# A CIN tower on one core: two more units split into three passes, and loads, gathers and copies put elsewhere in the round

## The chip, the core and the metric

The kernel runs on one core of a Trainium2 chip. Its time is the device time in microseconds (us) of one execution; the profile holds one such execution, taken by the hardware profiler. TensorE is PE in the profile (PEld: its weight load), VectorE is DVE, ScalarE is ACT, GpSimd is POOL, SyncE is SP.

## What is computed

```python
e = stack([tbl_f[ids[:, f]] for f in range(39)])            # 1024 x 39 x 16, fp32, gathered rows
h = x = e
for W, b in ((W0, b0), (W1, b1), (W2, b2)):                 # 128 outputs each
    z = einsum('bfd,bgd->bfgd', x, h)                       # 39*39, 39*64, 39*64 products
    cur = relu(einsum('bfgd,fgl->bld', z, W.reshape(39, -1, 128)) + b)
    h, direct = cur[:, :64], cur[:, 64:]                    # the last layer is direct whole
z = concat(directs, 1).sum(-1)                              # 1024 x 256
y = relu(relu(concat(z, dense_ctx) @ W_top1 + b) @ W_top2 + b) @ W_top3
```

## The kernel before

The 1024 x 16 columns (sample, d) are cut into 32 steps of 512 columns; one batch of 128 samples gives four steps. A round `r` runs 24 units in a fixed order: units 0 to 9 are layer 1 of step r+1, units 10 to 19 layer 2 of step r, units 20 to 23 layer 0 of step r+3. Rounds -3 to -1 fill this pipeline, rounds 1 to 24 are a hardware loop of eight rounds run three times, the rest is written out to round 31.

A unit is one tile z of products (128 rows, 2 x 512 columns) and its contraction with the weights:

- **DVE** multiplies x (from SBUF) by h (from PSUM) into a ring of eight z tiles (`pair`, L528; layer 0: L570).
- A unit of kind F is contracted as it is, in full fp32: two matmuls (L815), each two records in the trace.
- Units of the kinds G and D are split: ACT copies z to a rounded zh (L660), z minus zh goes to zl, and PE runs six one-pass matmuls: zh with the weights' low part (L824), zh with the high part (L825), zl with the high part (L832). For kind G the subtraction runs on POOL (L291), for kind D on DVE (L581). Rings: eight zh, four zl.

The string `KINDS` gives the kind of each unit: nine G (0, 2, 5, 7, 11, 13, 16, 18, 21), two D (4, 14), thirteen F. Each engine's program is written out in the order of units and waits for semaphores; there is no scheduler. What an engine does beside the units is hung on a unit's number in its `round_`:

- PE transposes the gathered rows of step r+3 into `xk` after unit 1 (`turn`, L804), four small matmuls.
- ACT copies `xk` to `xc` after its copy of unit 2 (`copy_xc`, L683; it waits for the transposes), reads out layer 2 of the round before at unit 0 (`take2`) and once in four rounds spreads a newly gathered batch (`copy_emb`, L675, at unit 0; such rounds are r = 1, 5, 9, ...). The read-outs `take0` and `take1` (L687) stand at units 11 to 17 and 20 to 23.
- SP, each round: writes xc to the DRAM tensor xT (L346), waits for it, loads xs from it (eleven DMAs, L354, for layer 0 of this round), then xq and xr (L366, L360, fourteen DMAs, for layer 1 of the next round).
- POOL gathers the 39 table rows of a batch by indirect DMAs (`gather`, L280), spread over four rounds, 9 or 10 a round, in rounds 1 to 24. Batches 0 and 1, 78 gathers, come before its first subtraction.
- DVE does the D subtraction of a unit two units late (`LAG_SUB = 2`), and the sums over d (L585) at units 3 and 13.

Ahead of round 0 POOL is busy with gathers, so split units of rounds below 0 are all done on DVE (`kind`):

```python
def kind(r, u):
    k = KINDS[u]
    return "D" if k == "G" and r < 0 else k
```

The sums of layers 1 and 2 use two PSUM banks in turn (`curM[r % 2]` and `curM[(r + 1) % 2]`).

Of the kernel before, what the change touches and what calls it, by code (L numbers as in the profile page):

```python
# [13 lines left out]
P = 128  # L14
B, F, D, L = 1024, 39, 16, 128
H = L // 2
# [16 lines left out]

KINDS = "GFGFDGFGFF" + "FGFGDFGFGF" + "FGFF"
UNITS = len(KINDS)
A_END, C_END = 10, 20
FIRST, LAST = -3, STEPS - 1
LOOP = 8  # L40
LOOPED = (1, 25)
NZ, NH, NL = 8, 4, 4
LAG_SUB = 2


def present(r, u):
# [5 lines left out]


def kind(r, u):
    k = KINDS[u]
    return "D" if k == "G" and r < 0 else k


ORDER = [(r, u) for r in range(FIRST, LAST + 1) for u in range(UNITS) if present(r, u)]
# [42 lines left out]
SPLIT_RUNS = [runs([u for u in PAIRED if (u < A_END) == (w == 0) and KINDS[u] != "F"]) for w in range(2)]  # L102
FULL_RUNS = [runs([u for u in PAIRED if (u < A_END) == (w == 0) and KINDS[u] == "F"]) for w in range(2)]
FIRST_FIELDS = 32


def cin_tower(nc, dense, ids, tables, w_top1, b_top1, w_top2, b_top2, w_top3, w0, w1, w2, b0, b1, b2, out):
# [4 lines left out]
    with ExitStack() as ctx:  # L112
# [141 lines left out]
        block = ctx.enter_context(nc.Block())  # L254

        def l0_bank(s):
            return curM[0] if s == 1 else curY

        def xk_bank(s):
            return {1: h2[:, 0:N], 2: h2[:, N:2 * N]}.get(s, xk[:, :])  # L260
# [13 lines left out]
        @block.gpsimd  # L274
        def _(pool):
            def load_ids(b, slot):
                pool.dma_start(idx[slot][:, :], ids[bass.ds(b * P, P), :]).then_inc(idx_loaded[slot], 16)

            def gather(f, slot, done):
                nc.gpsimd.indirect_dma_start(  # L280
                    out=emb[slot][:, f * D:(f + 1) * D], out_offset=None, in_=tables[f],
                    in_offset=bass.IndirectOffsetOnAxis(ap=idx[slot][:, f:f + 1].bitcast(U32), axis=0),
                ).then_inc(done, 16)

            def subtract(r, u, j):
                n = split_rows(u)
                before = ring_before(r, u, NL)
                if before is not None:
                    pool.wait_ge(z_used, NUM[before] + 1 + ZU * j)
                pool.wait_ge(hi_ready, SNUM[r, u] + 1 + SU * j)  # L290
                nc.gpsimd.tensor_tensor(zl[0:n, SNUM[r, u] % NL, :], z[0:n, z_slot(r, u), :],  # L291
                                        zh[0:n, SNUM[r, u] % NH, :], ALU.subtract).then_inc(lo_pool, 1)

            def round_(r, j=0):

                b = (r + 7) // 4
                part = (r + 7) % 4
                gathers = list(range(F * part // 4, F * (part + 1) // 4)) if 1 <= r <= 24 else []
                if gathers and r == 1:
                    pool.wait_ge(gathered_first, 16 * FIRST_FIELDS)  # L300
                    pool.wait_ge(gathered[0], 16 * (F - FIRST_FIELDS) + 16 * F * j)
                    load_ids(2 + 2 * j, 0)
                if gathers and part == 0:
                    pool.wait_ge(turned, 4 * (b - 1) + 8 * j)
                    pool.nop(nofuse=True)
                spread = [u for u in range(UNITS) if present(r, u)]
                f = 0
                for n, u in enumerate(spread):
                    if kind(r, u) == "G":
                        subtract(r, u, j)  # L310
                    if gathers and n == 2 and part == 0:
# [12 lines left out]
            nc.gpsimd.memset(ident[:], 1.0).then_inc(ident_zeroed, 1)  # L324
            pool.wait_ge(ident_zeroed, 1)
            nc.gpsimd.affine_select(out=ident[:], in_=ident[:], compare_op=ALU.is_equal, fill=0.0, base=0,
                                    pattern=[[-1, P]], channel_multiplier=1).then_inc(ident_ready, 1)
            pool.wait_ge(first_idx_loaded[0], 16)
            for f in range(F):
                gather(f, 0, gathered_first if f < FIRST_FIELDS else gathered[0])  # L330
            pool.wait_ge(first_idx_loaded[1], 16)
            for f in range(F):
                gather(f, 1, gathered[1])
            round_(0)
            with pool.Fori(0, 3) as j:
# [7 lines left out]
        def _(sp):  # L343
# [24 lines left out]

            def round_(r, j=0):
                t = r + 3  # L370
                if t < STEPS:
                    sp.wait_ge(xc_copied, t + 1 + LOOP * j)
                    sp.nop(nofuse=True)
                    write_x(t + LOOP * j, t % 2)
                    sp.wait_ge(xT_written[t % 2], 32 * (t // 2 + 1) + 16 * LOOP * j)
                    sp.nop(nofuse=True)
                    for p in range(4):
                        sp.wait_ge(z_ready, NUM[r - 1, C_END + p] + 1 + ZU * j)
                        sp.nop(nofuse=True)
                        load_xs(t + LOOP * j, p)  # L380
                t = r + 2
                if t < STEPS:
                    sp.wait_ge(z_ready, NUM[r, A_END] + 1 + ZU * j)
                    sp.nop(nofuse=True)
                    load_xq(t + LOOP * j, t % 2)
                    for k in range(3):
                        sp.wait_ge(z_ready, NUM[r, A_END + 3 * k + 3] + 1 + ZU * j)
                        sp.nop(nofuse=True)
                        load_xr(t + LOOP * j, t % 2, k)


            sp.dma_start(idx[0][:, :], ids[0:P, :]).then_inc(first_idx_loaded[0], 16)
# [84 lines left out]
        def _(dve):  # L477
# [126 lines left out]
            def round_(r, j=0):  # L604
                behind = []
                for u in range(UNITS):
# [9 lines left out]
                        sum_direct(r, j)  # L616
                    if u == 13 and r >= 1:
                        sum_last(r - 1, j)
                    if NUM[r, u] >= LAG_SUB:
                        lo = ORDER[NUM[r, u] - LAG_SUB]  # L620
                        if kind(*lo) == "D":
                            subtract(*lo, j)

            for r in range(FIRST, 1):
# [12 lines left out]
        def _(act):  # L637
# [71 lines left out]
            def take1(r, i, j):  # L709
                s = r + 1  # L710
                if i == 0:
                    act.wait_ge(z_used, NUM[r, A_END - 1] + 1 + ZU * j)
                    act.wait_ge(z_ready, NUM[r, C_END - 1 if r >= 0 else UNITS - 1] + 1 + ZU * j)
                    if s >= 2:
                        act.wait_ge(sumA, s - 1 + LOOP * j)
                take(i, h2, curM[r % 2], bias1, read1, direct[s % 2][H:P, :])

            def take2(s, j):
                act.wait_ge(z_used, NUM[s, C_END - 1] + 1 + ZU * j)
                if s >= 2:  # L720
                    act.wait_ge(sumB, s - 1 + LOOP * j)
                relu(last[s % 2][:, :], curM[(s + 1) % 2][:, :], bias2[:, :], read2)

            def round_(r, j=0):
                if r == -2:
# [2 lines left out]
                for u in range(UNITS):  # L728
                    if present(r, u):
                        hi(r, u, j)  # L730
                    if u == 0 and r >= 1:
                        take2(r - 1, j)
                    if u == 0 and r >= 1 and (r + 3) % PER_B == 0 and r <= STEPS - 4:
                        copy_emb((r + 3) // PER_B, j)
                    if u == 2 and 0 <= r <= STEPS - 4:
                        copy_xc(r + 3, j)
                    if u == A_END - 1 and r == -1:
                        for i in range(7):
# [60 lines left out]
        def _(pe):  # L799
# [36 lines left out]
            def round_(r, j=0):  # L836
                for u in range(UNITS):
                    if not present(r, u):
                        continue
                    if u < A_END:  # L840
                        if u == 0 and r >= 1:
                            pe.wait_ge(read2, r + LOOP * j)
                        contract(r, u, j, curM[r % 2], u == 0, u == A_END - 1)
                        if u == 1 and 0 <= r <= STEPS - 4:
                            t = r + 3
                            pe.wait_ge(emb_copied, t // PER_B + 1 + 2 * j)
                            pe.wait_ge(z_ready, NUM[r - 1, UNITS - 1] + 1 + ZU * j)
                            pe.wait_ge(xc_copied, t + LOOP * j)
                            turn(t, t // PER_B, j)
                    elif u < C_END:  # L850
                        if u == A_END:
                            pe.wait_ge(read1, 7 * (r + 1) + RU * j)
                        contract(r, u, j, curM[(r + 1) % 2], u == A_END, u == C_END - 1)
# [108 lines left out]
```

## Time and profile before

| | |
|---|---|
| median of 3 runs | 1315.17 us (1315.1 to 1315.84) |
| profiled execution | 1313.62 us, span of its instructions 1311.8 us |
| PE busy | 1237.0 us (94%) |
| DVE busy | 1043.8 us (80%) |
| POOL busy | 1002.3 us (76%) |
| ACT busy | 719.8 us (55%) |
| HBM traffic | 121 GB/s over the span |

The span runs from the first instruction of the program to its last; the profiled execution's own time is 1.8 us longer. Busy shares are means over a fill (about the first 110 us), 24 rounds with gathers, seven without, and a tail. A busy PE is not one at its peak: what a unit costs there is read from the distance between the starts of neighbouring units.

### The profile page before, as it was taken

Reading aid. Unit: us, or ns where it says so; the run is one execution under the profiler, and the core shown is the slowest. Engines: PE = TensorE matmul, PEld = TensorE weight load, DVE = VectorE, ACT = ScalarE, POOL = GpSimd, SP = SyncE. Lnnn points to the kernel's source line nnn. Section 1 sums busy time; section 2 is a strip of 40 time slices with the busy share of each in tenths; the row PEclk is TensorE's granted clock in tenths of the full one; section 3 lists DMA queues with packets and bytes.
Section 4 is the critical chain, followed back from the end, with each engine's and each line's share of the span. In section 5 each row is a group of like instructions: output and inputs, shape, how many; then the busy total and the mean of one; then the engine's idle time right before and its main releaser. Section 6 shows DMA issues by size and latency. Waiting matters only on the chain.

```text
span 1311.8 us, 16444 instructions
## 1 busy us (share of the span) xinstructions
PE 1237.0 (94%) x3980; PEld 724.9 (55%) x3980; DVE 1043.8 (80%) x937; ACT 719.8 (55%) x903; POOL 1002.3 (76%) x605
## 2 busy tenths in 40 slices
PE   0189999999999999999999999999999999999999
PEld 0145565555555655555556555555565556565545
DVE  2088788998888889988888899888888988879831
ACT  1146556566565565655655656556556666556442
POOL 7786688988888889888888898888888965556621
PEclk9999999999999999999999999999999999999999
DMA  9297545666544456665555556655455666545100
GB/s 182 53 216 163 115 113 121 140 144 144 119 118 113 110 122 140 143 143 119 112 117 112 123 140 144 142 118 120 112 114 117 140 141 142 135 113 129 26 0 1
DMA packets 103455, 157.98 MB, mean 120 GB/s; under 512 B 20954, under 2 KB 33131, under 8 KB 103245
## 3 DMA queue, kind: packets, MB, share of 16 engines
q1 hardware_dynamic: 93179, 154.16, 51.3%
q0 software_dynamic: 10176, 2.70, 2.4%
q8 instruction: 37, 0.61, 0.2%
q14 instruction: 63, 0.52, 0.1%
HBM read 152.91 MB, written 6.19 MB: 121 GB/s over the span
## 4 chain that ended last, share of the span: by engine, by line
PE 58%; POOL 18%; issue 17%; DMA 2%; DVE 2%; SPq 1%; ACT 0%; POOLq 0%; DVEq 0%; ACTq 0%
PE curM L815 28%; POOL zl L291 10%; POOL emb L280 8%; PE curM L832 8%; PE curM L824 6%; PE curM L825 6%; PE curY L815 5%; DMA xr<-xT 1%; PE h L910 1%; DVE z L528 1%; SPq L354 1%; PE curY L825 1%; PE curY L824 1%; PE curY L832 1%; SPq L360 1%
## 5 line engine op out<-in xcount | busy, mean ns | idle before, releaser
L291 POOL TENSOR_TENSOR zl<-z,zh 128x1024 fp32r<-128x1024 f32 (+1 forms) x281 | 673.1, 2400 | 223.7 <-ACT zh L660 215.5
L528 DVE TENSOR_TENSOR z<-xr,h 128x1024 f32<-128x1024 f32 x576 | 669.1, 1213 | 20.1 <-PE curM L815 13.9
L815 PE MATMUL curM<-z,wf 128*128 128x512 f32 (+2 forms) x1290 | 582.0, 599 | 0.0
L660 ACT ACTIVATE zh<-z 128x1024 fp32r<-128x1024 f32 (+1 forms) x352 | 368.0, 1054 | 287.0 <-DVE z L528 245.7
L280 POOL DMA_INDIRECT emb<-in_tbl_dram,idx x312 | 325.1, 1042 | 68.2 <-issue 57.6
L824 PE MATMUL curM<-zh,wl 128*128 128x512 f32 (+1 forms) x642 | 345.4, 538 | 6.2 <-ACT zh L660 4.5
L815 PEld LDWEIGHTS curM<-z,wf 128*128 128x128 f32 (+2 forms) x1290 | 226.7, 188 | 211.4 <-issue 189.7
L581 DVE TENSOR_TENSOR zl<-z,zh 128x1024 fp32r<-128x1024 f32 (+1 forms) x71 | 136.3, 1920 | 161.9 <-ACT zh L660 161.9
L825 PE MATMUL curM<-zh,wh 128*128 128x512 f32 (+1 forms) x642 | 252.2, 393 | 0.0
L832 PE MATMUL curM<-zl,wh 128*128 128x512 f32 (+1 forms) x642 | 204.7, 400 | 5.4 <-POOL zl L291 2.8
L824 PEld LDWEIGHTS curM<-zh,wl 128*128 128x128 f32 (+1 forms) x642 | 121.6, 189 | 80.0 <-issue 50.2
L825 PEld LDWEIGHTS curM<-zh,wh 128*128 128x128 f32 (+1 forms) x642 | 121.3, 189 | 69.0 <-issue 53.4
L815 PE MATMUL curY<-z,wf 117*128 117x512 f32 x310 | 145.2, 598 | 7.4 <-DVE z L570 7.4
L570 DVE TENSOR_TENSOR z<-xk,xs 117x1024 f32<-117x1024 f32 x120 | 122.3, 1078 | 32.9 <-DMA xs<-xT 32.9
L832 PEld LDWEIGHTS curM<-zl,wh 128*128 128x128 f32 (+1 forms) x642 | 116.5, 188 | 47.1 <-POOL zl L291 22.4
L687 ACT ACTIVATE h<-curM,bias 32x512 f32<-32x512 f32 (+1 forms) x198 | 127.9, 646 | 9.6 <-DVE z L528 2.7
L687 ACT ACTIVATE h<-curY,bias 64x512 f32<-64x512 f32 (+1 forms) x186 | 120.2, 646 | 10.9 <-PE curY L815 6.2
L683 ACT ACTIVATE xc<-xk 39x512 f32<-39x512 f32 x30 | 17.8, 592 | 171.3 <-PE xk L804 171.3
L815 PEld LDWEIGHTS curY<-z,wf 117*128 117x128 f32 x310 | 59.0, 191 | 70.0 <-issue 65.8
L528 DVE TENSOR_TENSOR z<-xq,h 128x1024 f32<-128x1024 f32 x64 | 75.2, 1215 | 0.0
L804 PEld LDWEIGHTS xk<-ident,emb 128*117 128x117 f32 x120 | 28.5, 285 | 30.6 <-ACT emb L670 19.2
L804 PE MATMUL xk<-ident,emb 128*117 128x128 f32 x120 | 26.4, 344 | 18.8 <-ACT emb L670 18.8
(97 smaller groups left out, 356.1 us busy)
## 6 DMA issues: line engine op xcount, KB each, us to landing
xr<-xT SPq DMA_DIRECT2D x384, 192.0 KB, 6.1
xs<-xT SPq DMA_DIRECT2D x288, 156.0 KB
xq<-xT SPq DMA_DIRECT2D x64, 256.0 KB, 5.7
emb<-in_tbl_dram,idx POOLq DMA_INDIRECT x312
xs<-xT SPq DMA_DIRECT2D x64, 78.0 KB
xT<-xc SPq DMA_DIRECT2D x32, 78.0 KB
xr<-in_L_rec_W_dram SPq DMA_DIRECT2D x16, 144.0 KB, 6.6
xT<-xc SPq DMA_DIRECT2D x32, 40.0 KB
```

The costliest lines, as they stand in the source:

```text
L280: nc.gpsimd.indirect_dma_start(out=emb[slot][:, f * D:(f + 1) * D], out_offset=None, in_=tables[f], in_offset=bass.IndirectOffsetOnAxis(ap ...
L291: nc.gpsimd.tensor_tensor(zl[0:n, SNUM[r, u] % NL, :], z[0:n, z_slot(r, u), :], zh[0:n, SNUM[r, u] % NH, :], ALU.subtract).then_inc(lo_poo ...
L528: return nc.vector.tensor_tensor(z[:, slot, :].rearrange("p (a n) -> p a n", a=2), x, h, ALU.mult)
L570: nc.vector.tensor_tensor(z[0:n, z_slot(r, u), 0:nt * N].rearrange("p (a b d) -> p a b d", a=nt, d=DQ), x, xs[0:n, t * N:(t + nt) * N].rea ...
L581: nc.vector.tensor_tensor(zl[0:n, SNUM[r, u] % NL, :], z[0:n, z_slot(r, u), :], zh[0:n, SNUM[r, u] % NH, :], ALU.subtract).then_inc(lo_dve, 1)
L660: nc.scalar.activation(zh[0:n, SNUM[r, u] % NH, :], z[0:n, z_slot(r, u), :], ACT.Copy).then_inc(hi_ready, 1)
L687: nc.scalar.activation(dst, src, ACT.Relu, bias=bias).then_inc(done, 1)
L804: mm = nc.tensor.transpose(xk_bank(t)[0:R0, c * P:(c + 1) * P], ev[:, DQ * (t % PER_B) + c, :], ident[:, :])
L815: mm = nc.tensor.matmul(cur[:, :], wf[rows, full_at(u), a, :], z[rows, z_slot(r, u), a * N:(a + 1) * N], start=start and i == 0, stop=stop ...
L824: nc.tensor.matmul(cur[:, :], wl[rows, w, a, :], zh[rows, h, cols], start=start and a == 0, stop=False)
L825: nc.tensor.matmul(cur[:, :], wh[rows, w, a, :], zh[rows, h, cols], start=False, stop=False)
L832: mm = nc.tensor.matmul(cur[:, :], wh[rows, w, a, :], zl[rows, l, a * N:(a + 1) * N], start=False, stop=stop and a == n - 1)
```

## The change

Two F units become split ones: unit 8 is D (a third a round on DVE), unit 19 is G (a tenth a round on POOL). In round 0 units below 16 are D as well. The D subtraction stands one unit late below round -1, four units late from there on. The transposes of step r+3 stand after unit 3 (8 in the rounds where a new batch begins, `fresh`), copy_xc after unit 11 (14), copy_emb at unit 6, take2 at unit 5. Layer 1 always uses `curM[0]`, layer 2 `curM[1]`. SP issues its loads in the order in which their buffers come free. Of the second batch 26 gathers stand before round 0, four of them ahead of a wait for the first loads (`x_begun`), and 13 in round 0. Between the first transposes and the first unit PE runs 28 small matmuls into h1 that nothing reads (`WARM`).

```diff
-KINDS = "GFGFDGFGFF" + "FGFGDFGFGF" + "FGFF"
+KINDS = "GFGFDGFGDF" + "FGFGDFGFGG" + "FGFF"
-LAG_SUB = 2
+LAST_AT = 5
 def kind(r, u):
     k = KINDS[u]
-    return "D" if k == "G" and r < 0 else k
+    return "D" if k == "G" and (r < 0 or (r == 0 and u < 16)) else k
+def fresh(r):
+    return (r + 3) % PER_B == 0
+def turn_at(r):
+    return 8 if fresh(r) else 3
+def copy_at(r):
+    return 14 if fresh(r) else 11
+def lag(r):
+    return 1 if r < -1 else 4
+EARLY_FIELDS, BETWEEN = 4, 26
+WARM = 28
...
# POOL
+                if r == 0:
+                    b, gathers = 1, list(range(BETWEEN, F))
...
-            for f in range(F):
+            for f in range(BETWEEN):
+                if f == EARLY_FIELDS:
+                    pool.wait_ge(x_begun, 1)
                 gather(f, 1, gathered[1])
...
# SP
+                for u in range(A_END, UNITS):
+                    if u == copy_at(r) and t < STEPS:
+                        sp.wait_ge(xc_copied, t + 1 + LOOP * j)
...
+                        write_x(t + LOOP * j, t % 2)
+                    if u == A_END and t - 1 < STEPS:
+                        sp.wait_ge(z_ready, NUM[r, A_END] + 1 + ZU * j)
...
+                        load_xq(t - 1 + LOOP * j, (t - 1) % 2)
+                    if u in (A_END + 3, A_END + 6, A_END + 9) and t - 1 < STEPS:
+                        sp.wait_ge(z_ready, NUM[r, u] + 1 + ZU * j)
...
+                        load_xr(t - 1 + LOOP * j, (t - 1) % 2, (u - A_END) // 3 - 1)
+                    if u == copy_at(r) + 3 and t < STEPS:
+                        sp.wait_ge(xT_written[t % 2], 32 * (t // 2 + 1) + 16 * LOOP * j)
...
+                            load_xs(t + LOOP * j, p)
...
# DVE
-                    if NUM[r, u] >= LAG_SUB:
-                        lo = ORDER[NUM[r, u] - LAG_SUB]
-                        if kind(*lo) == "D":
+                    for back in (1, 4):
+                        lo = ORDER[NUM[r, u] - back] if NUM[r, u] >= back else None
+                        if lo is not None and lag(lo[0]) == back and kind(*lo) == "D":
                             subtract(*lo, j)
...
# ACT
-                    if u == 0 and r >= 1:
+                    if u == 6 and r >= 1 and fresh(r) and r <= STEPS - 4:
+                        copy_emb((r + 3) // PER_B, j)
+                    if u == LAST_AT and r >= 1:
                         take2(r - 1, j)
-                    if u == 0 and r >= 1 and (r + 3) % PER_B == 0 and r <= STEPS - 4:
-                        copy_emb((r + 3) // PER_B, j)
-                    if u == 2 and 0 <= r <= STEPS - 4:
+                    if u == copy_at(r) and 0 <= r <= STEPS - 4:
                         copy_xc(r + 3, j)
...
# PE
-                        if u == 0 and r >= 1:
-                            pe.wait_ge(read2, r + LOOP * j)
-                        contract(r, u, j, curM[r % 2], u == 0, u == A_END - 1)
-                        if u == 1 and 0 <= r <= STEPS - 4:
+                        if u == 0 and r >= 0:
+                            pe.wait_ge(read1, 7 * (r + 1) + RU * j)
+                        contract(r, u, j, curM[0], u == 0, u == A_END - 1)
+                        if u == turn_at(r) and 0 <= r <= STEPS - 4:
...
+            for c in range(WARM):
+                nc.tensor.matmul(h1[:, c % DQ * P:(c % DQ + 1) * P], ident[:, :], ident[:, :], start=True, stop=True)
```

How ACT's program stands around the start of a looped round. Before, from the copy of unit 0 on (zh rows are the copies of the split units 0, 2, 4, 5; `last` is take2):

```order
L660 ACTIVATE zh<-z 128x1024
L687 ACTIVATE last1<-curM0,bias2 128x512
L656 REGISTER_ALU
L660 ACTIVATE zh<-z 128x1024
L680 REGISTER_ALU
L683 ACTIVATE xc1<-xk 39x512
L656 REGISTER_ALU
L660 ACTIVATE zh<-z 128x1024
```

Now, from the copy of unit 5 on (zh rows: units 5, 7, 8 and 11):

```order
L688 ACTIVATE zh<-z 128x1024
L715 ACTIVATE last1<-curM1,bias2 128x512
L684 REGISTER_ALU
L688 ACTIVATE zh<-z 128x1024
L684 REGISTER_ALU
L688 ACTIVATE zh<-z 128x1024
L684 REGISTER_ALU
L688 ACTIVATE zh<-z 128x1024
L708 REGISTER_ALU
L711 ACTIVATE xc1<-xk 39x512
```

The copy of the transposes, which waits for PE, moved from behind the copy of unit 2 to behind that of unit 11.

How DVE's program stands in round 0. Before (z<-xr1,h1 are products of layer 1, z<-xq0,h2 the first of layer 2, zl a subtraction of kind D):

```order
L528 TENSOR_TENSOR z<-xr1,h1 128x1024 x4
L585 TENSOR_REDUCE zq<-direct0 128x128
L528 TENSOR_TENSOR z<-xr1,h1 128x1024 x3
L581 TENSOR_TENSOR zl<-z,zh 128x1024
L528 TENSOR_TENSOR z<-xr1,h1 128x1024 x2
L528 TENSOR_TENSOR z<-xq1,h1 128x1024
L528 TENSOR_TENSOR z<-xq0,h2 128x1024
```

Now (the first zl is unit 21 of round -1, the others units 0, 2, 4 and 5 of round 0):

```order
L556 TENSOR_TENSOR z<-xr1,h1 128x1024 x2
L609 TENSOR_TENSOR zl<-z,zh 117x1024
L556 TENSOR_TENSOR z<-xr1,h1 128x1024 x2
L613 TENSOR_REDUCE zq<-direct0 128x128
L556 TENSOR_TENSOR z<-xr1,h1 128x1024
L609 TENSOR_TENSOR zl<-z,zh 128x1024
L556 TENSOR_TENSOR z<-xr1,h1 128x1024 x2
L609 TENSOR_TENSOR zl<-z,zh 128x1024
L556 TENSOR_TENSOR z<-xr1,h1 128x1024 x2
L609 TENSOR_TENSOR zl<-z,zh 128x1024
L556 TENSOR_TENSOR z<-xq1,h1 128x1024
L609 TENSOR_TENSOR zl<-z,zh 128x1024
```

Where DVE had one subtraction beside the ten products of layer 1, it now has five, and the first of the round stands behind the fifth product.

## Rows read from the trace of the kernel before

**Rows 1.** Stretches: length, busy us (instructions) by engine, PE's granted clock, DMA share, GB/s.
```profile
400.00:600.00 200.00, 198.80 (x640) 116.94 (x638) 171.74 (x153) 117.17 (x146) 170.46 (x103) 1.00 0.54 121
```
**Rows 2.** Chain that ended last: start us, us, what; the row that recurs each round.
```profile
198.22 4.69 PE curM L815 x12
...
1022.15 4.69 PE curM L815 x12
1059.15 4.69 PE curM L815 x12
```
**Rows 3.** Who waited for whom: us in total, times, longest us.
```profile
POOL zl L291 <- ACT zh L660: 215.5, 72, 20.7
...
ACT xc L683 <- PE xk L804: 171.3, 30, 7.9
```
**Rows 4.** Timeline of PE: start us, us, what [idle before <- who ended it].
```profile
401.77 1.88 PE L815 MATMUL curM<-z,wf 128*128 128x512 f32 x4
403.49 1.88 PE L815 MATMUL curY<-z,wf 117*128 117x512 f32 x4
...
431.58 0.39 PE L824 MATMUL curM<-zh,wl 128*128 128x512 f32 x1
...
432.96 1.88 PE L815 MATMUL curM<-z,wf 128*128 128x512 f32 x4
```
**Rows 5.** Timeline of POOL in a looped round.
```profile
406.49 4.71 POOL L291 TENSOR_TENSOR zl<-z,zh 128x1024 fp32r<-128x1024 f32 x2
...
415.75 2.50 POOL L291 TENSOR_TENSOR zl<-z,zh 128x1024 fp32r<-128x1024 f32 x1 [3.42 <-ACT zh L660]
...
419.38 2.40 POOL L291 TENSOR_TENSOR zl<-z,zh 128x1024 fp32r<-128x1024 f32 x1
421.93 0.96 POOL L280 DMA_INDIRECT emb<-in_tbl_dram,idx  x1 [0.16 <-issue]
423.20 0.95 POOL L280 DMA_INDIRECT emb<-in_tbl_dram,idx  x1 [0.30 <-issue]
424.17 2.38 POOL L291 TENSOR_TENSOR zl<-z,zh 128x1024 fp32r<-128x1024 f32 x1
...
427.68 2.39 POOL L291 TENSOR_TENSOR zl<-z,zh 128x1024 fp32r<-128x1024 f32 x1
```
**Rows 6.** Timeline of POOL and of DVE where subtractions of both meet.
```profile
465.88 2.38 POOL L291 TENSOR_TENSOR zl<-z,zh 128x1024 fp32r<-128x1024 f32 x1
468.41 1.77 POOL L280 DMA_INDIRECT emb<-in_tbl_dram,idx  x1 [0.16 <-issue]
...
465.98 3.37 DVE L581 TENSOR_TENSOR zl<-z,zh 128x1024 fp32r<-128x1024 f32 x1
469.27 3.47 DVE L528 TENSOR_TENSOR z<-xr,h 128x1024 f32<-128x1024 f32 x3
```
**Rows 7.** Timeline of DVE in a looped round.
```profile
423.81 0.69 DVE L585 TENSOR_REDUCE zq<-last 128x128 f32<-128x512 f32 x1
...
431.08 3.47 DVE L528 TENSOR_TENSOR z<-xr,h 128x1024 f32<-128x1024 f32 x3
434.48 4.07 DVE L570 TENSOR_TENSOR z<-xk,xs 117x1024 f32<-117x1024 f32 x4
```
**Rows 8.** Timelines of the fill: POOL and DVE, then PE.
```profile
93.51 1.96 POOL L280 DMA_INDIRECT emb<-in_tbl_dram,idx  x1 [0.30 <-issue]
...
80.98 3.48 DVE L528 TENSOR_TENSOR z<-xr,h 128x1024 f32<-128x1024 f32 x3
...
93.43 1.23 DVE L581 TENSOR_TENSOR zl<-z,zh 128x1024 fp32r<-128x1024 f32 x1
...
105.23 4.70 DVE L528 TENSOR_TENSOR z<-xr,h 128x1024 f32<-128x1024 f32 x4 [1.05 <-DMA xr<-xT]
...
64.61 3.75 PE L815 MATMUL curY<-z,wf 117*128 117x512 f32 x4 [7.36 <-DVE z L570]
...
147.03 0.80 PE L824 MATMUL curM<-zh,wl 128*128 128x512 f32 x1
```

More of the change, by code:

```diff
@@ L227, in cin_tower @@
         xT_written = [sem(f"xT_written{i}") for i in range(2)]
+        x_begun = sem("x_begun")
         xs_loaded = [sem(f"xs_loaded{i}") for i in range(4)]
@@ L256, in l0_bank @@
         def l0_bank(s):
-            return curM[0] if s == 1 else curY
+            return curM[1] if s == 1 else curY
         def xk_bank(s):
@@ L302, in round_ @@
                     load_ids(2 + 2 * j, 0)
-                if gathers and part == 0:
+                if gathers and r > 0 and part == 0:
                     pool.wait_ge(turned, 4 * (b - 1) + 8 * j)
@@ L310, in round_ @@
                         subtract(r, u, j)
-                    if gathers and n == 2 and part == 0:
+                    if gathers and r > 0 and n == 2 and part == 0:
                         pool.wait_ge(idx_loaded[b % 2], 16 * (b // 2) + 16 * j)
@@ L370, in round_ @@
                 t = r + 3
[L371 to L378, printed above, removed]
-                        sp.nop(nofuse=True)
[L380 to L387, printed above, removed]
-                        sp.nop(nofuse=True)
-                        load_xr(t + LOOP * j, t % 2, k)
+                for u in range(A_END, UNITS):
+                    if u == copy_at(r) and t < STEPS:
+                        sp.wait_ge(xc_copied, t + 1 + LOOP * j)
+                        sp.nop(nofuse=True)
+                        write_x(t + LOOP * j, t % 2)
+                    if u == A_END and t - 1 < STEPS:
+                        sp.wait_ge(z_ready, NUM[r, A_END] + 1 + ZU * j)
+                        sp.nop(nofuse=True)
+                        load_xq(t - 1 + LOOP * j, (t - 1) % 2)
+                    if u in (A_END + 3, A_END + 6, A_END + 9) and t - 1 < STEPS:
+                        sp.wait_ge(z_ready, NUM[r, u] + 1 + ZU * j)
+                        sp.nop(nofuse=True)
+                        load_xr(t - 1 + LOOP * j, (t - 1) % 2, (u - A_END) // 3 - 1)
+                    if u == copy_at(r) + 3 and t < STEPS:
+                        sp.wait_ge(xT_written[t % 2], 32 * (t // 2 + 1) + 16 * LOOP * j)
+                        sp.nop(nofuse=True)
+                        for p in range(4):
+                            sp.wait_ge(z_ready, NUM[r - 1, C_END + p] + 1 + ZU * j)
+                            sp.nop(nofuse=True)
+                            load_xs(t + LOOP * j, p)
             sp.dma_start(idx[0][:, :], ids[0:P, :]).then_inc(first_idx_loaded[0], 16)
@@ L451, in _ @@
                 load_xs(2, p)
+            sp.sem_inc(x_begun, 1)
             for k in range(3):
@@ L715, in take1 @@
                         act.wait_ge(sumA, s - 1 + LOOP * j)
-                take(i, h2, curM[r % 2], bias1, read1, direct[s % 2][H:P, :])
+                take(i, h2, curM[0], bias1, read1, direct[s % 2][H:P, :])
             def take2(s, j):
@@ L721, in take2 @@
                     act.wait_ge(sumB, s - 1 + LOOP * j)
-                relu(last[s % 2][:, :], curM[(s + 1) % 2][:, :], bias2[:, :], read2)
+                relu(last[s % 2][:, :], curM[1][:, :], bias2[:, :], read2)
             def round_(r, j=0):
@@ L850, in round_ @@
                     elif u < C_END:
-                        if u == A_END:
-                            pe.wait_ge(read1, 7 * (r + 1) + RU * j)
-                        contract(r, u, j, curM[(r + 1) % 2], u == A_END, u == C_END - 1)
+                        if u == A_END and r == 0:
+                            pe.wait_ge(read0, 7 * 2)
+                        if u == A_END and r >= 1:
+                            pe.wait_ge(read2, r + LOOP * j)
+                        contract(r, u, j, curM[1], u == A_END, u == C_END - 1)
                     else:
```

## Prediction

> **What bounds the kernel now.** I read the stretches first, then the chain that ended last, the waits, and the timelines of one looped round. In the middle of the program PE is busy 198.80 of 200 us at full granted clock, DVE 171.74 and POOL 170.46 [rows 1]: PE is the bound. The chain shows the length of a round by a row that recurs: from 198.22 to 1022.15 lie 22 rounds, so 37.45 us a round. The next one, the first without gathers on POOL, takes 37.00 [rows 2]. So some 0.45 us a round of PE's time hang on POOL, and a round of PE alone is 37.0 us.
>
> The waits show why the others are not further ahead. ACT waits 171.3 us in 30 pieces for the transposes, and POOL 215.5 us for ACT's copies [rows 3]. Once a round ACT stands at its copy of xc, behind unit 2, until PE has come to unit 1; nothing behind it on ACT is made, and POOL idles 3.42 us [rows 5].
>
> **PE's saving.** F costs 1.72 us (403.49 less 401.77), a split unit 1.38 (432.96 less 431.58) [rows 4]. Two units a round save 2 x 0.34 = 0.68. PE alone would then need 37.0 - 0.68 = 36.3 us a round.
>
> **POOL.** Two subtractions back to back take 4.71, so 2.36 each; from one to the next with a gather between them 3.51 (427.68 less 424.17), so a gather is 1.15; with two gathers 4.79, so the second is 1.28 [rows 5]. A looped round after the change has ten subtractions and, in three rounds of four, ten gathers: 10 x 2.36 + 9 x 1.15 + 1.28 = 35.23. In the fourth, with nine gathers, 33.95. The mean is 34.9. Before, it was one subtraction less, 32.5, and the idle time hid everything.
>
> To this the D subtractions have to be added. Where DVE's subtraction starts during one of POOL (465.98 in a POOL subtraction that began at 465.88), it takes 3.37 us in place of 1.23 [rows 6, 8], and the gather that follows on POOL takes 1.77 in place of 0.96 [rows 5, 6]: each holds the other off. So a D costs POOL 0.81 us here. At the low end is the POOL subtraction of 415.75, which began when D was nearly done: 2.50 for 2.38, so 0.12 [rows 5]. At the high end is the gather of 93.51, begun just after a D: 1.96 for 0.96, so 1.00 [rows 5, 8]. What I take: POOL subtracts in 23.6 of 34.9 us, 68% of its time, at 0.81; the rest at the middle of the two ends, 0.56. That gives 0.73 for each, 2.2 for three. POOL then needs **37.1 us a round**, more than PE's 36.3: the forecast is that POOL becomes the bound of rounds 1 to 24, and that of PE's 1.1 us only 0.35 a round are won: 24 x 0.35 = **8.4 us**. This needs the pause of 3.42 us to go. It does: ACT's copy of xc now comes eight units later on ACT, and the transposes only two later on PE, so PE has been there when ACT asks.
>
> A rule of the Trainium skill speaks for more. In "SBUF — State Buffer", section "Who interferes with whom", it says that VectorE's tensor_tensor with two SBUF inputs keeps out GpSimd instructions that read SBUF, but does not stall the making of DMA descriptors (called inferred there). By it the gathers would lose nothing to a D. The row shows the contrary, 1.77 us [rows 6], so I go by the row; what the rule would make of the time is the first rival.
>
> **Rounds 25 to 31** have no gathers. Six units 8 and seven units 19 are left there: 13 x 0.34 = **4.4 us** won, with POOL at 10 x 2.36 = 23.6 us far from the bound.
>
> **The fill.** DVE starts round -1 at 80.98 and PE starts round 1 at 147.03 [rows 8]. In the new order round 0 has nine D and round -1 seven, four units late. From the start of round -1 to the subtraction of unit 14 in round 0 stand 32 full products, 16 subtractions, one half product and one sum. A product takes 1.13 (434.48 less 431.08, by three) [rows 7], a free subtraction lasts as long (1.23 with the overlap) [rows 8], the small ones some 0.6: 48 x 1.13 + 1.2 = 55.5. If the earlier part gets 1 us faster (PE's first records are 3.75 for the later 1.88 [rows 4, 8], and the small matmuls run just ahead of them; fewer gathers beside the first loads), and xr is waited for about 1 us as before [rows 8], unit 14 is ready at 80 + 55.5 + 1 = 136.5. Behind it PE has the last part of unit 14, and units 15 to 23: 0.6 + 4 x 1.72 + 4 x 1.38 + half an F 0.86 = 13.9, so round 1 starts at 150.4: **3.4 us lost**. The bounds: 2 us won, if the loads come earlier by what the held back gathers leave them and the small matmuls spare all the slow records; 6 us lost, if POOL, with 13 gathers and four subtractions in round 0, is late as well.
>
> **Costed at nothing.** The waits for read1 at unit 0 and read2 at unit 10 are met before ACT's copies of these units, which PE needs anyway. The loads of xs come later in the round: xc is copied at unit 11, and nine products, 10 us, lie before their use; if that cover goes, DVE waits at unit 20, with PE up to eight z tiles behind it. ACT has two copies more, 2 us in a round in which it is busy 22 (117.17 of 200 us [rows 1]).
>
> **The sum:** -8.4 - 4.4 + 3.4 = -9.4 us on the profiled execution's span of 1311.8, or its own time of 1313.6. That time lies 1.6 below the median of 1315.17, so on the scale of the median 1315.2 - 9.4 = **1306 us**.
>
> **Rivals.**
> 1. *PE stays the bound.* The D may fall where POOL loses little, next to a gather that has begun. It takes less than (36.3 - 34.9) / 3 = 0.46 us for each D. Then 24 x 1.15 + 4.4 - 3.4 = 28.6 won: 1287 us. Between the two prices lie 1287 to 1300. For it: D was cheap at 415.75 [rows 5]. Against: most D behind it met POOL in full, as in [rows 6]. Chance 0.30. By the page's rule above, this is the rival that would come.
> 2. *The lock makes POOL slower than the round was.* If every D finds POOL at work and the gather waits it out from the start, 3 x 1.00 + 34.9 = 37.9 us a round: 24 x 0.45 = 11 lost, with the other terms +10: 1325 us. With 0.81 for all three it is 37.3 and 1312. It decides the sign from 0.86 each on. Nothing idles on POOL then, so each D must find it at something. Chance 0.18 for over 1313.
> 3. *DVE becomes the bound* and the kernel slower. DVE's round without D: 20 x 1.13 + 4.0 for layer 0 + some 1.5 of sums = 28.1 [rows 7]. Three D that each wait out a whole subtraction of POOL, 3.29 from start to next start [rows 6], make 38.0: 24 x 0.55 = 13 lost, with the rest +12: 1327 us. It needs over 3.1 us for each D on the mean; a D that comes at any time in a POOL subtraction waits half of that. Chance 0.06.
> 4. *The pause does not go*, since ACT now stands at unit 11 in the same way: POOL has 37.1 + 3.4 = 40.5 a round: +72 us. Only if DVE and ACT run more than seven units ahead of PE, which the eight z tiles bar. Chance 0.02.
>
> **How the numbers follow.** The forecast, 1300 to 1312, has 0.44. I take about 0.2% of the time, 2.6 us, as what a measurement can tell: faster is below 1312.5, slower over 1317.8. Faster: forecast and first rival, less their edge: 0.70. Slower: the third, the fourth and most of the second: 0.18. The same: 0.12. The range leaves out the far ends, a PE that loses nothing and a lock at full price: 1288 to 1319.
>
> **What would show it.** Right: a recurring row of PE every 37.0 to 37.2 us in rounds 2 to 24 and every 36.3 after them; POOL without the pause of 3.4 us, PE waiting for POOL's zl at units 18 to 21; gathers of 1.8 us three times a round; DVE not waiting for ACT at D; PE's round 1 at about 150 us. Wrong: PE without waits at 36.3 us, so rival 1; POOL back to back at 37.5 or more, rival 2; D of 3.3 us three times a round with DVE never idle, rival 3; a round 1 that starts earlier than 147 us, the term of the fill.

## The result

The changed kernel takes **1351.58 us** (median of 8 runs, 1347.33 to 1355.21) beside 1314.78 (8 runs) for the kernel before in the same comparison: ratio 1.028, 95% interval 1.026 to 1.030. The forecast was 1306, in a range of 1288 to 1319. The profiled execution took 1357.12 us, more than any of the eight, and its span is 1355.2, so what is read from its trace below adds up to 43.4 us and not to the 36.8 between the medians.

The stretch that [rows 1] showed for the kernel before, now (same columns):

```profile
400.00:600.00 200.00, 192.94 (x642) 118.91 (x641) 181.56 (x154) 125.81 (x153) 183.55 (x104) 0.97 0.58 124
```

PE has lost 6 us of 200, and DVE and POOL have risen from 86% and 85% to 91% and 92%. The granted clock is no longer full everywhere.

The waits (us in total, times, longest), where [rows 3] stood:

```profile
DVE z L598 <- DMA xs<-xT: 119.3, 55, 30.5
POOL zl L313 <- ACT zh L688: 115.8, 50, 17.0
...
PE curM L860 <- DVE zl L609: 28.4, 25, 2.1
...
PE curM L860 <- POOL zl L313: 10.1, 15, 1.3
```

ACT's wait for the transposes, 171.3 us before, has fallen to 1.6, and POOL's wait for ACT has halved: the pause of [rows 5] is gone. In its place DVE waits for xs, and PE waits for subtractions, DVE's more than POOL's.

The difference of the spans, 43.4 us, by the starts of the rounds on PE's timeline (the first zh row on curM behind the rows on curY): 7.6 in the fill (round 1 starts at 154.61, not at 147.03 [rows 8]), 34.2 in rounds 1 to 24 (932.9 against 898.7 us), 2.7 in rounds 25 to 28, and 1.1 won behind them. The looped rounds are very unlike: 36.23 us at best, with PE never idle, and about 40 to 42 in the rounds behind one in which a batch begins and at the two turns of the loop. PE's timeline at the start of round 1, then at the start of such a long round (round 6) and of the next, 41.74 us apart:

```profile
154.61 0.79 PE L852 MATMUL curM<-zh,wl 128*128 128x512 f32 x1
...
346.68 0.80 PE L852 MATMUL curM<-zh,wl 128*128 128x512 f32 x1
...
388.42 0.79 PE L852 MATMUL curM<-zh,wl 128*128 128x512 f32 x1
```

Three places show where the time goes.

**First place: rounds in which a batch begins.** DVE at layer 0, units 20 to 23, in round 5, then SP's queue at that time:

```profile
336.72 1.22 DVE L598 TENSOR_TENSOR z<-xk,xs 117x1024 f32<-117x1024 f32 x1 [4.81 <-DMA xs<-xT]
339.11 1.22 DVE L598 TENSOR_TENSOR z<-xk,xs 117x1024 f32<-117x1024 f32 x1 [1.16 <-DMA xs<-xT]
342.41 1.23 DVE L598 TENSOR_TENSOR z<-xk,xs 117x1024 f32<-117x1024 f32 x1 [2.08 <-DMA xs<-xT]
```

```profile
326.50 0.35 SPq L372 DMA_DIRECT2D xT<-xc  x1
327.03 0.32 SPq L373 DMA_DIRECT2D xT<-xc  x1
327.57 1.81 SPq L386 DMA_DIRECT2D xr<-xT  x4
329.85 6.24 SPq L380 DMA_DIRECT2D xs<-xT  x11
```

xc is written at 326.5 and SP issues the loads of xs from 329.85 to 336.1; DVE, which wanted the first of them at 331.9, loses 8.05 us.

**Second place: the round behind it**, with DVE late. POOL, DVE and PE (one answer of the timeline):

```profile
368.81 0.96 POOL L302 DMA_INDIRECT emb<-in_tbl_dram,idx  x1 [0.16 <-issue]
...
369.19 4.08 DVE L609 TENSOR_TENSOR zl<-z,zh 128x1024 fp32r<-128x1024 f32 x1
...
369.79 2.39 POOL L313 TENSOR_TENSOR zl<-z,zh 128x1024 fp32r<-128x1024 f32 x1
...
372.34 1.77 POOL L302 DMA_INDIRECT emb<-in_tbl_dram,idx  x1 [0.16 <-issue]
...
373.33 0.74 PE L860 MATMUL curM<-zl,wh 128*128 128x512 f32 x2 [2.08 <-DVE zl L609]
```

D (unit 14) starts 0.38 us into a gather and ends only after the whole subtraction that follows on POOL: 4.08 us where a free one takes 1.23 [rows 8]. PE stands 2.08 us for it. What comes next on PE:

```profile
373.90 3.23 PE L843 MATMUL curM<-z,wf 128*128 128x512 f32 x4
376.15 1.42 PE L852 MATMUL curM<-zh,wl 128*128 128x512 f32 x1
```

```profile
366.00:374.00 8.00, 5.92 (x23) 3.89 (x22) 8.00 (x5) 4.63 (x6) 7.65 (x5) 1.00 0.93 206
374.00:378.00 4.00, 4.00 (x9) 1.99 (x8) 3.13 (x4) 3.48 (x5) 3.80 (x4) 0.57 1.06 180
```

An F unit took 1.88 by the same row in [rows 4]; here it takes 3.23. The stretches say why: after 8 us in which PE was busy 5.92, the granted clock is 0.57, close to the lower of its two levels (1.2 of 2.4 GHz), for some 4 us. A short stall thus costs PE a second time. In the loop this execution has five such stretches, each 3.4 us long at a granted clock of 0.50, in rounds behind one in which a batch begins (from 220.7, 374.3, 531.3, 845.3 and 998.9), and two more at the turns.

**Third place: the turn of the loop**, two times:

```profile
463.07 2.35 DVE L556 TENSOR_TENSOR z<-xr,h 128x1024 f32<-128x1024 f32 x2 [7.32 <-issue]
```

DVE stands 7.32 us and waits for nothing that the profile shows. At the same turn the kernel before shows 0.79 us on DVE's timeline:

```profile
439.33 2.35 DVE L528 TENSOR_TENSOR z<-xr,h 128x1024 f32<-128x1024 f32 x2 [0.79 <-issue]
```

### The profile page after: what moved, and what is told of

Read it like the earlier page. It is cut to its first block, busy times and chain, and to the rows that moved or that the text cites. A ratio compares the mean times of both kernels' runs of the same rounds, so it can differ in the third digit from the quotient of the medians.

```text
span 1355.2 us, 17194 instructions
## 1 busy us (share of the span) xinstructions
PE 1243.8 (92%) x4164; PEld 760.5 (56%) x4164; DVE 1132.3 (84%) x977; ACT 795.5 (59%) x969; POOL 1124.2 (83%) x631
## 4 chain that ended last, share of the span: by engine, by line
PE 36%; DVE 23%; issue 15%; DMA 10%; POOL 7%; SPq 6%; ACT 1%; DVEq 1%; POOLq 0%; ACTq 0%
DVE z L556 15%; PE curM L843 13%; DVE zl L609 7%; DMA xs<-xT 6%; PE curM L860 5%; PE curM L852 5%; PE curM L853 5%; POOL emb L302 4%; PE curY L843 4%; SPq L380 4%; POOL zl L313 3%; DMA xr<-xT 3%; SPq L386 2%; PE h L943 1%; DVE zq L613 1%
## 5 line engine op out<-in xcount | busy, mean ns | idle before, releaser
L313 POOL TENSOR_TENSOR zl<-z,zh 128x1024 fp32r<-128x1024 f32 x307 | 749.6, 2449 | 123.4 <-ACT zh L688 115.8
L688 ACT ACTIVATE zh<-z 128x1024 fp32r<-128x1024 f32 (+1 forms) x416 | 439.7, 1058 | 452.2 <-DVE z L556 348.7
L843 PE MATMUL curM<-z,wf 128*128 128x512 f32 (+2 forms) x1034 | 478.0, 613 | 0.0
L302 POOL DMA_INDIRECT emb<-in_tbl_dram,idx x312 | 370.3, 1187 | 93.4 <-issue 57.1
L852 PE MATMUL curM<-zh,wl 128*128 128x512 f32 (+1 forms) x770 | 400.5, 520 | 8.7 <-ACT zh L688 8.6
L853 PE MATMUL curM<-zh,wh 128*128 128x512 f32 (+1 forms) x770 | 303.3, 394 | 0.0
L860 PE MATMUL curM<-zl,wh 128*128 128x512 f32 (+1 forms) x770 | 247.1, 402 | 39.3 <-DVE zl L609 28.4
L843 PEld LDWEIGHTS curM<-z,wf 128*128 128x128 f32 (+2 forms) x1034 | 181.3, 192 | 166.2 <-issue 147.1
L609 DVE TENSOR_TENSOR zl<-z,zh 128x1024 fp32r<-128x1024 f32 (+1 forms) x109 | 225.0, 2064 | 2.8 <-ACT zh L688 2.8
L852 PE MATMUL curY<-zh,wl 117*128 117x512 f32 x62 | 36.2, 584 | 1.6 <-ACT zh L688 1.6
```

The lines of the kernel that those rows point to most:

```text
L302: nc.gpsimd.indirect_dma_start(out=emb[slot][:, f * D:(f + 1) * D], out_offset=None, in_=tables[f], in_offset=bass.IndirectOffsetOnAxis(ap ...
L609: nc.vector.tensor_tensor(zl[0:n, SNUM[r, u] % NL, :], z[0:n, z_slot(r, u), :], zh[0:n, SNUM[r, u] % NH, :], ALU.subtract).then_inc(lo_dve, 1)
L688: nc.scalar.activation(zh[0:n, SNUM[r, u] % NH, :], z[0:n, z_slot(r, u), :], ACT.Copy).then_inc(hi_ready, 1)
L843: mm = nc.tensor.matmul(cur[:, :], wf[rows, full_at(u), a, :], z[rows, z_slot(r, u), a * N:(a + 1) * N], start=start and i == 0, stop=stop ...
L852: nc.tensor.matmul(cur[:, :], wl[rows, w, a, :], zh[rows, h, cols], start=start and a == 0, stop=False)
L853: nc.tensor.matmul(cur[:, :], wh[rows, w, a, :], zh[rows, h, cols], start=False, stop=False)
```

## The experiments

Two theories after the result. **A:** the loads of xs come too late in the rounds where a batch begins. **B:** three D and ten G are more than POOL can do in a round, since subtractions of DVE and the work of POOL hold each other off (the lock, [rows 6]). The turn of the loop and the fill are two further suspects. Medians, and ratios to the kernel before (1315.0 to 1315.2 in these comparisons; the ratio is worked out over all runs, so it is not quite the quotient of the medians):

| run | us | ratio, 95% interval |
|---|---|---|
| e1 loads earlier where a batch begins | 1334.91 | 1.0143 [1.0115, 1.0170] |
| e2 change with the old KINDS | 1315.96 | 1.0013 [0.9999, 1.0027] |
| e3 before with the new KINDS | 1379.09 | 1.0484 [1.0463, 1.0504] |
| e4 change, fill's gathers undone | 1345.77 | 1.0235 [1.0218, 1.0253] |
| e5 = e1, third D alone | 1311.64 | 0.9978 [0.9966, 0.9989] |
| e6 = e1, tenth G alone | 1310.10 | 0.9955 [0.9940, 0.9969] |
| e7 = e1, no gathers in the loop | 1300.74 | 0.9895 [0.9878, 0.9911] |
| e8 = e1, loop written out | 1326.20 | 1.0086 [1.0062, 1.0109] |
| e9 = e6, loop written out | 1299.75 | 0.9873 [0.9856, 0.9890] |
| e10 = e9, old lag in the fill | 1299.31 | 0.9882 [0.9867, 0.9897] |
| e11 = e10, no small matmuls | 1296.55 | 0.9865 [0.9850, 0.9880] |
| e12 = e11, fill's gathers and G as before | **1291.73** | 0.9820 [0.9806, 0.9833] |

**e1: transposes, copies and loads two units earlier in the fresh rounds.**

```diff
 def turn_at(r):
-    return 8 if fresh(r) else 3
+    return 6 if fresh(r) else 3
 def copy_at(r):
-    return 14 if fresh(r) else 11
+    return 12 if fresh(r) else 11
-                    if u == 6 and r >= 1 and fresh(r) and r <= STEPS - 4:
+                    if u == 4 and r >= 1 and fresh(r) and r <= STEPS - 4:
                         copy_emb((r + 3) // PER_B, j)
```

> The changed kernel, with the transposes after unit 6 in place of 8, copy_emb at 4 for 6 and copy_xc at 12 for 14 in the rounds where a batch begins, so that xs is loaded two units earlier and ahead of a part of xr. Theory A (the loads of these rounds come late, DVE loses its lead there and PE stands a round later): DVE's waits for xs there fall from 7 to 9 us to 2 to 4, the rounds behind them from 40 to 42 us to 37, the time to 1320 to 1335 us. Theory B (three D and ten G with the lock between DVE and POOL are too much, the loads only show it): less than 8 us won, 1343 to 1352 us.

16.7 us less than the change. DVE's waits for xs in these rounds fall to 3.6 us or less. Outside the turns of the loop the rounds are now more alike, 36.7 to 38.4, still over the 36.3 that PE needs, with PE idle 0.1 to 1.8 us in each; the last ones, without gathers, take 36.14 and 36.19. Of the stretches at the low clock in the loop only the two at its turns are left, so by the traces a part of what this edit wins is the clock. A holds for 16.7 us; what is left is in every round.

**e2 and e3: the parts apart.** e2 is the change with the old string, e3 the kernel before with the new one:

```diff
-KINDS = "GFGFDGFGDF" + "FGFGDFGFGG" + "FGFF"
+KINDS = "GFGFDGFGFF" + "FGFGDFGFGF" + "FGFF"
```

> The changed kernel with the old kinds: units 8 and 19 in full fp32 again, all else as changed. Theory A: DVE still waits 5 to 9 us for xs in the rounds where a batch begins; PE's rounds are 37.0 us otherwise; 1318 to 1330 us, slower than before. Theory B: with two D and nine G everything fits, no PE waits in rounds 2 to 24 whatever the loads do: 1306 to 1314 us, of which the fill still costs some 5 us.

> The kernel before with the new kinds alone (unit 8 of kind D, unit 19 of kind G). Theory A: the loads are early here, so nothing is late but what waits behind ACT's copy of xc; POOL keeps its pause of about 3 us a round on top of 37 us of work: 40 us a round, 1360 to 1380 us. Theory B: the same direction, with D of over 3 us three times a round, DVE without idle time, and PE waiting for D more than for POOL.

e2's time lies between the two ranges, but its rounds go as B has it: PE is never idle at 36.85 us a round, although DVE waits 4 to 9 us for xs in the fresh rounds: with fewer subtractions the late loads alone cost nothing there. The moves thus win 0.6 in most rounds over the 37.45 of [rows 2], and give back 5.5 us in the fill (round 1 at 152.49) and about 9 in the rounds at the two turns of the loop and just behind them (37.6 to 39.5 us). e3 is the slowest of all, and goes as A has it: ACT's pause stands, DVE waits for ACT at D as it did in the kernel before (161.9 us in 33 pieces there), and PE waits for POOL's zl and hardly for DVE's (1.0 us), where B expected more waits for D. DVE's largest wait in e3, then PE's for POOL:

```profile
DVE zl L581 <- ACT zh L660: 160.8, 32, 13.8
...
PE curM L832 <- POOL zl L291: 40.8, 37, 1.9
```

DVE has no wait put down to "issue" in e3; e2 has one for `pair`, 14.5 us in two pieces. So the stop at the turn goes with the moves, of which the order of the loads is one, and not with the kinds.

**e4: the fill's gathers and kinds as before.**

```diff
-    return "D" if k == "G" and (r < 0 or (r == 0 and u < 16)) else k
+    return "D" if k == "G" and r < 0 else k
-EARLY_FIELDS, BETWEEN = 4, 26
+EARLY_FIELDS, BETWEEN = 40, 39
```

(with the wait for `x_begun` and the gathers of round 0 taken out)

> The changed kernel with the old fill: all 78 gathers ahead of round 0, POOL doing all G of round 0, no wait for the first loads. The fill is 7.6 us longer in the changed kernel than before (PE starts round 1 at 154.6 for 147.0). Both theories: 4 to 8 us of it come back, 1343 to 1348 us; nothing comes back if the later rounds hold the time anyway.

Round 0 takes 39.1 us in place of 41.3, but round -1 starts 1.3 later, so round 1 starts at 153.81, only 0.8 sooner. This edit alone does not give the fill back. The 5.8 us by which the time falls, as was expected, so come from elsewhere: in its trace rounds 1 and 2 take 36.17 and 38.37 us in place of 38.71 and 41.92.

**e5, e6, e7: what in the round is too much.** e5 has unit 19 as F, e6 unit 8; e7 has both units split, but of each batch of the loop only the last gather (`gathers = [F - 1] if 1 <= r <= 24 and part == 3 else []`).

> The base is e1 (the change, with fresh rounds turned at unit 6 and copied at unit 12, 1334.9 us); here unit 19 is F again, so three D and nine G a round. Theory B (POOL has become the bound, each D costs it some 0.93): POOL needs 32.5 + 3 x 0.93 = 35.3 us a round, PE 36.65, so PE bounds the round again: recurring rounds of 36.7 to 36.9, 24 x 0.9 = 22 us less than e1, 1311 to 1316. Rival (it is the third D on DVE that the round cannot bear, whatever POOL does): rounds stay at 37.4 or more, 1327 to 1333.

> Base e1; unit 8 is F again, so two D and ten G a round. Theory B: POOL needs 34.9 + 2 x 0.93 = 36.8, PE 36.65, the two about level: rounds of 36.8 to 37.0, 1314 to 1319. Rival (the third D on DVE alone is what costs): PE bounds, no wait for POOL at all, rounds of 36.65, 1309 to 1312.

> Base e1; of every batch from the third on only the last of the 39 gathers is made, so the sums of those batches are of old rows; all else stands. Theory B: POOL has 23.6 us of subtractions and 2.8 for the D, 26.4 a round: PE bounds at 36.3, and the time falls by 24 x 1.4 = 33 us to 1298 to 1305. Rival (late loads and the turn of the loop hold the rounds, not POOL): under 12 us less than e1, 1323 to 1330.

e5 and e7 go as B has it. e6 does not: 1310.10 us, with most rounds at 36.5, is what its rival said, where B had rounds of 36.8 to 37.0 and 1314 to 1319 us. But the rival's reason, that the third D alone is what costs, falls with e5, where the rounds with three D are at PE's bound. It takes both units together. Each unit alone gives rounds of 36.5 (e5 mostly 36.51 to 36.55, e6 36.49 to 37.0, but for round 1 and the turns), no gathers 36.16 to 36.19, so PE wins 0.34 a unit when it bounds. From 190 to 1060 us POOL waits 47.3 us for ACT's copies in e5, 16.6 in e6: with ten G and two D it is nearly level with PE. The same stretch of ten rounds (columns as in [rows 1]; the loop's second turn lies in it) without the gathers, e7:

```profile
640.00:1000.00 360.00, 357.08 (x1216) 224.70 (x1216) 327.38 (x289) 237.40 (x287) 262.70 (x103) 0.99 0.58 129
```

DVE keeps all three D and is busy 91%, yet PE is at its bound. So the third D is not too much for DVE by itself; it is beside a full POOL. The rival of e7, late loads and the loop, would have left 1323 or more.

**e8: no turn of the loop.** `LOOP = 24`, `Fori(0, 1)`, and POOL's loads of indices at r = 1, 9, 17 and 4, 12, 20.

> Base e1; the 24 looped rounds are written out as one pass of a loop, so no engine comes to the end of a loop's body between them. Theory (DVE's stop of 7 us at the turn of the loop, twice, was hidden while DVE had idle time and is not now): the rounds at 8, 9, 16, 17 fall from 40.2 to 41.3 us to the 37.7 of the others, 4 x 3.1 = 12 us less, 1320 to 1325. Rival (the stop is the cost of fetching instructions, which the longer program pays in more places): no gain, 1332 to 1340.

8.7 us less, most of the 12 expected (1326.20, just over the 1320 to 1325); the turns' rounds of 40.2 to 41.3 are gone, but a round still takes 37.8 on the mean. From the start of round 2 at 192.25 to that of the first round without gathers at 1062.02 are 23 rounds: 37.82 each. POOL in one of them, with ten gathers, and the three D of DVE in it:

```profile
681.10 4.74 POOL L313 TENSOR_TENSOR zl<-z,zh 128x1024 fp32r<-128x1024 f32 x2
686.00 0.96 POOL L302 DMA_INDIRECT emb<-in_tbl_dram,idx  x1 [0.16 <-issue]
686.97 2.41 POOL L313 TENSOR_TENSOR zl<-z,zh 128x1024 fp32r<-128x1024 f32 x1
689.54 1.77 POOL L302 DMA_INDIRECT emb<-in_tbl_dram,idx  x1 [0.16 <-ACT zh L688]
...
695.16 1.79 POOL L302 DMA_INDIRECT emb<-in_tbl_dram,idx  x1 [0.30 <-ACT zh L688]
...
706.63 1.77 POOL L302 DMA_INDIRECT emb<-in_tbl_dram,idx  x1 [0.16 <-issue]
...
719.05 4.73 POOL L313 TENSOR_TENSOR zl<-z,zh 128x1024 fp32r<-128x1024 f32 x2
```

```profile
688.33 2.14 DVE L609 TENSOR_TENSOR zl<-z,zh 128x1024 fp32r<-128x1024 f32 x1
...
694.92 1.21 DVE L609 TENSOR_TENSOR zl<-z,zh 128x1024 fp32r<-128x1024 f32 x1
...
703.43 4.13 DVE L609 TENSOR_TENSOR zl<-z,zh 128x1024 fp32r<-128x1024 f32 x1
```

The same stretch as in e7, in e8:

```profile
640.00:1000.00 360.00, 347.49 (x1180) 216.72 (x1179) 339.16 (x282) 227.78 (x274) 342.27 (x190) 1.00 0.57 121
```

From pair to pair POOL takes 37.95 us. Nothing on it waits longer than the 0.16 to 0.30 that each gather shows, and that holds in all 23 rounds: POOL is the bound. Three gathers, one for each D, take 1.77 to 1.79 in place of 0.96. One of these D began in a subtraction of POOL (688.33), one ahead of a gather (694.92), one in a gather (703.43). Once in four rounds POOL also issues a load of indices, and such a round takes it 38.5 to 38.7 us:

```profile
454.65 0.58 POOL L299 DMA_DIRECT2D idx<-in_ids_dram  x1
```

**e9 to e12: do the causes add up?** e9 joins e6 and e8. e10 sets the lag of D to two units in all rounds below 1 (`return 2 if r < 1 else 4`), e11 also `WARM = 0`, e12 also e4's edit.

> e6 (two D and ten G, 1310.1 us) with the 24 looped rounds written out as one pass. If the two causes add up, the four rounds at the turns of the loop (40.0 to 40.7 us in e6) fall to the 36.5 of the others: 4 x 3.9 = 15.6 us less, 1293 to 1297, faster than both kernels. Rival (as in e8, part of the gain is lost, since POOL is level with PE and has no room to catch up): 1299 to 1303.

> e9 with the D subtractions two units late in all rounds below 1, as in the kernel before (e9: one late below round -1, then four). Theory (the step from one unit late to four costs round -1 three products of DVE, about 2.5 to 3 us, since DVE is the bound of the fill): round 1 starts 2 to 3 us earlier, at 149, and the time is that much below e9. Rival (the fill is bound by the number of D and the loads, whatever their order): within 0.7 us of e9.

> e10 without the 28 small matmuls between the first transposes and the first unit. Theory (they only take their own time on PE in a stretch that waits for loads, or spare a few slow records): within 1 us of e10 either way. Rival (they hold back the first units): round 1 starts over 1.5 us earlier than in e10.

> e11 with the gathers of the second batch back before round 0 and the split units of round 0 back on POOL, so the fill has the order of the kernel before, but for the loads and copies. Theory (16 D in two rounds are what DVE cannot bear, round 0 at 40.2 us against 38.3 before): round 0 falls to about 38.3 and round 1 starts at 147 to 148. Rival (as in e4, the gathers ahead delay the first loads by about as much): round 0 shorter, but round 1 no earlier than in e11.

e9 is 10.4 below e6, as its rival had it: the long rounds at the turns go, but nine of the 24 take 37.0 to 38.2 us. That fits a POOL that is level with PE and has little to catch up with. In e10 the theory misses and the rival holds: round -1 falls from 31.4 to 28.9 as expected, but round 0 grows from 40.2 to 41.4 and the time is the same within 0.5 us; this fits that DVE owes the 14 subtractions of the two rounds wherever they stand. In e11 round -1 starts 1.4 us earlier, round 1 1.0 (150.45 for 151.46), and the median falls by 2.8. The executions of the two runs overlap, so the time does not decide between the theory (within 1 us) and its rival (round 1 over 1.5 us earlier). The traces show what the small matmuls do. With them PE's first record takes 1.88 us as was hoped, but starts at 64.81 where it starts at 64.16 without them and takes 3.75. Behind it the granted clock is lower with them. From 66 to 92 us, e10 and then e11:

```profile
66.00:92.00 26.00, 19.42 (x44) 10.06 (x43) 18.53 (x18) 10.43 (x13) 6.32 (x5) 0.80 1.00 226
...
66.00:92.00 26.00, 20.83 (x53) 11.15 (x52) 19.62 (x19) 10.91 (x13) 5.95 (x6) 0.93 1.01 216
```

The change and the kernel before have the same two values, 0.80 and 0.93. That the clock costs the 1 us at round 1 was not tried by itself. e12 has round 0 at 37.8 and PE at round 1 at 147.98:

```profile
147.98 0.79 PE L846 MATMUL curM<-zh,wl 128*128 128x512 f32 x1
```

```profile
640.00:1000.00 360.00, 359.30 (x1202) 220.97 (x1200) 319.69 (x279) 225.97 (x276) 341.45 (x197) 1.00 0.59 128
```

PE is busy 359.3 of 360 us at full clock, as in [rows 1], but in rounds of 36.5 to 37.2. e12 is 1.8% faster than the kernel before and 4.4% faster than the change (1291.73 to 1351.58, 59.9 us). By this way of runs it splits into 16.7 for the late loads (change to e1), 8.7 for the turn of the loop (e1 to e8), 26.5 for the third D beside ten G (e8 to e9), and 8.0 for the three parts of the fill (e9 to e12). The shares depend on the order: without the third D the turn is worth 10.4 (e6 to e9).

## Why the prediction was wrong

The largest miss is the term of rounds 1 to 24: 8.4 us won were forecast, 34.2 lost were measured in the profiled execution. The price of D, the late loads of xs and the turn of the loop each have a part in it. The fill is the next.

- **PE's saving, 0.34 a unit: right.** PE alone needs 36.16 to 36.19 a round with both units (e7), where 36.3 was forecast.
- **The pause of ACT goes: right.** POOL runs back to back in e8, and DVE no longer waits for ACT at D; e3, which keeps the pause, is 64 us over the kernel before.
- **"POOL becomes the bound": right in kind, too small in size.** With late loads and turns out of the way the round is 37.82 us, not 37.1, and POOL is never idle in it. Three sizes were off. A D was priced at 0.73, since a third of its meetings were taken at 0.56; over the 69 D of e8's rounds it costs POOL 0.84 on the mean, in nearly all of them 0.81 or more, so 0.3 a round were missing. A slot of subtraction and gather takes 3.54 (686.00 to 689.54) for 3.51, over nine slots 0.3. The load of indices, 0.6 once in four rounds, was not counted, which is 0.15 a round. Together that is the missing 0.7. Over 24 rounds the 8.4 us to be won turn into 24 x (37.82 - 37.45) = 8.9 lost. In kind this is the second rival (37.9 a round, 1325 us), to which the prediction gave 0.18. That e8 takes 1326.2 us, so near to it, is in part luck: its D cost 0.84 and not the rival's 1.00, and its fill lost 7.1 where the rival counted 3.4. One sign missed as well: in e8's rounds PE waits more for DVE's zl (16.8 us) than for POOL's (9.2).
- **"Costed at nothing": the loads of xs. Wrong, 16.7 us.** The cover of nine products was counted for a copy at unit 11. In every fourth round the copy stands at unit 14, so six are left; DVE loses about 8 us (336.72 to 342.41 above). The prediction said what would then be late, DVE at unit 20, and that PE is up to eight z tiles behind it. e2 shows that this would have been enough with the old kinds. That a full POOL leaves nothing to catch up with fits this, but was not tried by itself. A part is the clock, which the prediction took as full: the five stretches of 3.4 us at 0.50 behind these rounds are an estimated 8.5 us of PE's time in the profiled execution (half of each), and e1 has none there.
- **The turn of the loop: not seen, 8.7 us.** The profile of before had 0.79 us there, on DVE's timeline, and no term of the sum stands for it. In the change and in e2, with the old kinds, it is 7.0 to 7.5.
- **The fill: 3.4 forecast, 7.6 measured**, over the upper bound of 6. DVE began round -1's products at 83.04 where 80 was taken and 80.98 stood before: the 1 us that the small matmuls and held-back gathers were to win became a loss. The small matmuls have a part in it: e11, without them, begins at 81.26, e10 at 82.25. The rest is the length of rounds -1 and 0, and with the gathers and subtractions of round 0 as before most of it goes (e12, which has no third D).
- **Rounds 25 to 31: 4.4 forecast, 1.6 lost** (2.7 less 1.1), since the last fresh round waits for xs as well. With less of that, in e1, they win 3.0 (146.55 for 147.9 to the tail, and 116.5 for 118.2).
- **The page's rule** (first rival) falls: the Trainium skill, "SBUF — State Buffer", section "Who interferes with whom", has the making of descriptors go on beside VectorE's tensor_tensor. The gathers at 1.77 to 1.79 speak against it in every D of e8's round, as [rows 6] did.

One correction to the part on the kernel before: the ring of zh has four tiles (NH = 4), like zl; eight are in the ring of z. No number rests on it.

## What to carry to other kernels

When work is moved to an engine that holds another off and is held off by it, do not take the mean price of their meetings from a profile with pauses: before, a D cost POOL 0.46 us on the mean of 46, in e8 0.84, in e12, with two D a round, 0.70. Once the engine has no idle time left, the full price, here 0.81, is the one to count with. A cover must be counted for each variant of a round, not for the usual one. Idle time on an engine that is not the bound also pays for stops that no term names, such as a loop's turn; before filling it, look at what it absorbs, and let each added unit run alone first: here, with the loads of e1, either one alone won a little (3.4 and 4.9 us), and both together lost.

## What the runs showed beyond that

- **A D that starts in a gather can wait longest.** D at 369.19, 0.38 us into a gather, did not run when the gather ended, but after the subtraction behind it: 4.08 us against 3.37 for one that began with a POOL subtraction [rows 6]. It is not so for all: in e12 the D at 350.17, 0.08 us into a gather, took 1.21, and the POOL subtraction behind the gather 2.58. Such early ones are the cheap D of e12. The change's D take 2088 ns on the mean (106 full ones), before 1951 (68), in e8's stretch 2472.
- **DVE's stop at the turn begins with busy DMA engines.** The stretches around it, and the DMA queues (packets, MB, share) from 455 to 464:

```profile
455.80:459.50 3.70, 3.70 (x14) 2.36 (x14) 0.00 (x0) 1.19 (x2) 3.40 (x3) 1.00 0.95 198
459.50:463.07 3.57, 3.57 (x11) 1.63 (x9) 0.00 (x0) 0.00 (x0) 1.55 (x2) 1.00 0.37 72
```

```profile
q1 hardware_dynamic: 612, 1.06, 55.8%
...
q14 instruction: 6, 0.05, 2.1%
q8 instruction: 1, 0.02, 0.7%
```

Two of the queues carry instructions (q14, q8), on the same DMA engines that are busy at 0.95 in the first half of the stop; in the second half they are busy at 0.37. That a fetch of instructions queues behind loads of xr would fit the first half, and that e3, with the old order of loads, has no such stop. It is not shown: a turn with the loads held back alone was not tried.
